# Stacking reads that go to every sixth partition instead of 16 neighbouring ones

### What is the reference?

```python
x = x + attn(layernorm(x))              # q, k: elu + 1, then rotary; softmax(q k^T / 4) v, plus a 3-tap convolution of v
x = x + xattn(ctx, layernorm(x), b, n)  # softmax(q k_mem^T / 4 + b + mask(n)) v_mem
x = x + ffn(layernorm(x))               # shared SwiGLU + top 8 of 64 experts, capacity 160
```

### Which lines change?

In `read_parts`, read j of a side filled partitions 16 j to 16 j + 15; now it fills partitions j, j + 6, j + 12, ..., j + 90. `DATA` is 96 and `TERMS` is 6. q and k are placed alike, so that the 96 rows over which the product sums are the same ones in another order. The number of reads, their order, their sources, packets and bytes are unchanged.

```diff
                     dst = (qT, kT)[side][i % 3]
                     src = stk[i % 2][side].rearrange("(h d) (a n) -> d h a n", d=D, a=3)
                     for j, name in enumerate(PART_ROWS[side]):
-                        eng.dma_start(dst[j * D:(j + 1) * D, :, :].rearrange("r (h b) n -> r h (b n)", b=2),
+                        eng.dma_start(dst[j:DATA:TERMS, :, :].rearrange("r (h b) n -> r h (b n)", b=2),
                                       src[:, :, PART[name], :]).then_inc(stacked[i % 3], 16)
```

### What did one profiled run look like?

The page is one execution under the profiler, slowest core; times in us unless marked ns, Lnnn a source line. Parts: engine busy times, 40 slices in busy tenths (PEclk is TensorE's granted clock), DMA queues, the critical chain, the costliest instruction groups (busy, mean ns, idle before and its releaser), DMA issues. The chain is left out here.

```text
span 1880.2 us, 35110 instructions
## 1 busy us (share of the span) xinstructions
PE 1615.5 (86%) x12306; PEld 1279.2 (68%) x12306; DVE 959.4 (51%) x2176; ACT 723.8 (38%) x1355; POOL 958.5 (51%) x1206
## 2 busy tenths in 40 slices
PE   4689999996778777878499995999999999999997
PEld 2355555553344444444388885999999999999997
DVE  5778888886778888887654331211121112111111
ACT  2467666665556555555333330111111111111111
POOL 5656565653325655564677771444444444444443
PEclk9889999998888888888699997999999999999999
DMA  6556555568867776675211102777777777777774
GB/s 175 93 89 103 95 94 93 86 96 149 148 116 121 140 145 119 130 108 101 100 24 46 45 24 82 249 253 245 241 262 248 235 235 251 257 245 251 257 242 127
DMA packets 136665, 287.65 MB, mean 153 GB/s; under 512 B 30404, under 2 KB 111492, under 8 KB 128228
## 3 DMA queue, kind: packets, MB, share of 16 engines
q1 hardware_dynamic: 109924, 262.41, 53.7%
q0 software_dynamic: 26624, 23.76, 7.6%
HBM read 234.79 MB, written 49.82 MB: 151 GB/s over the span
## 5 line engine op out<-in xcount | busy, mean ns | idle before, releaser
L654 ACT ACTIVATE ex<-bank 128x512 f32<-128x512 f32 x512 | 301.1, 597 | 284.2 <-PE bank L513 280.2
L784 DVE TENSOR_REDUCE nm<-bank 128x2 f32<-128x512 f32 x512 | 345.3, 683 | 118.8 <-PE bank L476 117.4
L1448 DVE TENSOR_TENSOR gTe<-bank,sge 128x480 f32<-128x480 f32 x128 | 84.1, 657 | 590.1 <-ACT sge L1424 590.1
L1336 POOL DMA_INDIRECT out<-yse,idx x128 | 184.8, 1444 | 382.5 <-DVE yse L1439 320.7
L476 PE MATMUL bank<-kT,qT 99*128 99x256 bf16 x1024 | 213.3, 292 | 156.5 <-DVE nm L784 83.7
L476 PEld LDWEIGHTS bank<-kT,qT 99*128 99x128 bf16 x1024 | 78.1, 101 | 314.3 <-DVE nm L784 139.2
L1379 PE MATMUL bank<-xgT,ew 128*128 128x160 f32 x1536 | 226.9, 305 | 20.0 <-DMA ew<-in_ew 19.4
L1379 PEld LDWEIGHTS bank<-xgT,ew 128*128 128x128 f32 x1536 | 216.2, 194 | 25.5 <-issue 23.1
L1424 ACT ACTIVATE sge<-bank 128x480 f32<-128x480 f32 x128 | 73.0, 570 | 410.1 <-PE bank L1379 410.1
L1379 PE MATMUL bank<-xgT,arena 128*128 128x160 f32 x1536 | 220.3, 300 | 1.9 <-DMA arena<-in_ew 1.7
L1379 PEld LDWEIGHTS bank<-xgT,arena 128*128 128x128 f32 x1536 | 211.0, 190 | 3.7 <-issue 3.1
(11 more groups left out here) (168 smaller groups left out, 2477.5 us busy)
## 6 DMA issues: line engine op xcount, KB each, us to landing
ew<-in_ew SPq DMA_DIRECT2D x32, 2304.0 KB, 9.0
arena<-in_ew SPq DMA_DIRECT2D x32, 2304.0 KB, 8.7
stk<-stg SPq DMA_DIRECT2D x32, 768.0 KB, 3.4
qT<-stk SPq DMA_DIRECT2D x192, 128.0 KB
kT<-stk SPq DMA_DIRECT2D x192, 128.0 KB
cx<-in_ctx SPq DMA_DIRECT2D x16, 512.0 KB, 6.5
rows<-row SPq DMA_DIRECT2D x16, 320.0 KB, 5.6
xt_dram<-xnT SPq DMA_DIRECT2D x16, 256.0 KB, 5.4
```

The lines of the kernel that those rows point to most:

```text
L654: a.activation(ex[:, h % (2 * G), :], bank[2 + h % 2][:], ACT.Exp, scale=float(D) ** -0.5)\
L784: v.tensor_reduce(nm[:, :, h], bank[h % 2][:].rearrange("p (t n) -> p t n", t=T), AX, ALU.max, negate=True).then_inc(max_found, 1)
L1336: pl.indirect_dma_start(out=y, out_offset=bass.IndirectOffsetOnAxis(ap=idx[k][:, c:c + 1].bitcast(U32), axis=0), in_=yse[par][:, c, :], in ...
```

### How fast was the old version?

| | us |
|---|---|
| median of 3 runs | 1868.67 (1863.31 to 1874.28) |
| the profiled execution | 1881.88 |
| its span | 1880.2 |

### What was expected?

TensorE's first scores of an item were taken to wait for its twelve slow reads. About 50 of 61.7 us of waits would go, 30 us kept because of VectorE: 1868.67 - 30 = 1839 us, range 1815 to 1870.

### Did it help?

Run time went down by 2.4%.

The median fell from 1866.03 us (4 runs, 1863.31 to 1874.28) to 1820.80 us (4 runs, 1819.50 to 1821.98), by 45.2 us. The ratio is 0.9757, with a 95% interval of 0.973 to 0.9783. The profiled execution after took 1821.39 us. The profiled execution of before, at 1881.88 us, lay 15.9 us above its median, so the two spans (1880.2 and 1819.7 us) differ by more than the medians do, and differences between the two traces are to be read with that in mind.

A forecast was written before the change was run, and what follows sets the result against it.

The forecast's parts named there:

- Direction and mechanism: Attention half: reads queue at few destinations (DMA share 1.15, 136 GB/s); spreading them cuts TensorE's waits; faster, chance 0.73.
- The time of the reads: One item's twelve reads: 1.5 MB takes 11.6 us at 136 GB/s, 7.1 us at an assumed 220 GB/s.
- the lower bound: SyncE's queue: issuing an item's twelve reads alone takes 5.5 us, so they cannot take less.
- the 50 us: TensorE, 60 to 900 us: with 4 to 5 us saved per item, about 50 of 61.7 us of waits go.
- the 19 waits: TensorE's first scores, 60 to 900 us: about two items in three expose their reads, by 3.2 us each, 61.7 us together.
- What VectorE takes back: Cross-attention: VectorE is busy 340.77 of 420 us, so only 30 of about 50 us are kept.
- The other side: Attention reads: scattered partitions slow each read, 12 reads taking 1 us more on all 32 items; about 1900 us, slower chance 0.06.
- rival for no change: Attention reads: 1 KB packets or the DRAM side set 136 GB/s; time stays near 1868 us, chance about a fifth.

### Why was the prediction right, and where its terms were off?

The forecast was 1839 us, 30 us faster. The kernel became 45.2 us faster (1866.03 to 1820.80 us) because the twelve reads of an item end 2.7 us sooner, and because in the first 20 of the 32 attention items TensorE's first scores waited for them. With the new placement kept but the reads held back until eleven heads of the item before were scored, the kernel took 1884.75 us, beside 1869.25 us for the kernel before; with the old placement and a quarter of the bytes left out it took 1827.82 us, beside 1872.41 us. Both times went with the landing of the reads and not with their placement.

**Direction and mechanism: right.** The prediction read the DMA share above one, at 136 GB/s, as packets queueing at few destinations, and expected TensorE's waits for the reads to go. With the same sizes and sources a packet fell from 125 to 50 ns in the mean, the reads ran at about 200 GB/s, and the waits for the reads and for the bias read behind them went from 61.7 to 8.2 us between 60 and 900 us; it had forecast that about 50 us of them go, and 53.5 did.

**The time of the reads: saved less than forecast.** The prediction assumed 220 GB/s and 4 to 5 us saved per item. Measured were 2.7 us. It took the issue time of before, 5.5 us for twelve reads, as the lower bound, and the issue itself became slower: 600 ns a read instead of 430 ns, 7.7 us for twelve. The reads now keep pace with their issue (128 KB in about 0.65 us, gaps included, is about 200 GB/s). So the 50 us came out right from a saving that was put too high, which is partly luck.

The prediction also took the 19 waits as alike, 3.2 us each. They were of two kinds. Two of the first scores before, in TensorE's timeline (start, length, in brackets the wait):

```profile
340.59 0.39 PE L476 MATMUL bank<-kT,qT 99*128 99x256 bf16 x2 [2.23 <-DMA kT<-stk]
...
492.56 0.61 PE L476 MATMUL bank<-kT,qT 99*128 99x256 bf16 x2 [5.68 <-DMA kT<-biasT]
```

Thirteen such waits between 82 and 418 us were 1.3 to 3.9 us long, 2.3 us in the mean, 29.9 us together; landing 2.7 us sooner would cover nearly all of that, and one wait of 1.0 us is left. Five between 443 and 543 us, at the last item of self-attention and the first four of cross-attention, were 5.2 to 7.6 us long, again 29.9 us together, and three with 7.2 us are left (the nineteenth, 1.9 us at 866 us, is gone). Here 2.7 us an item is not enough by itself. I put the rest down to a loop, by argument: late reads delay the item's scores, these delay the next write and the next reads, and so the waits add up. How close the landing now is to the scores two runs with the new placement show: held back until nine heads of the item before were scored, and so issued some 2 us later, the reads cost nearly nothing (1824.42 us); held back until eleven, the kernel took 60 us more than that.

**What VectorE takes back: too much, and in the wrong stage.** The prediction kept only 30 of 50 us, because VectorE was busy 340.77 of 420 us in cross-attention. But most of the waits for the reads lay ahead of that stretch. TensorE's waits of before, from 0 to 480 us:

```profile
PE bank L476 <- DMA kT<-stk: 43.9, 15, 7.6
PE bank L476 <- DVE nm L784: 7.8, 12, 2.0
PE bank L476 <- DMA kT<-biasT: 5.2, 1, 5.2
```

and from 480 to 900 us:

```profile
PE bank L476 <- DVE nm L784: 75.9, 77, 2.0
PE bank L476 <- DMA kT<-biasT: 18.9, 4, 6.1
```

Of 68.0 us of waits for the reads and the bias read, 49.1 us lay in the first stretch, where VectorE was waited for only 7.8 us. The same first stretch after the change:

```profile
PE bank L476 <- DVE nm L784: 20.3, 34, 1.8
PE bank L476 <- DMA kT<-biasT: 7.2, 3, 4.4
PE bank L476 <- DMA kT<-stk: 3.9, 2, 2.9
```

VectorE took back 12.5 us there and 14.5 us from 60 to 900 us, not 20. The stretch holds more items after the change than before; taken by items, 9.9 us of the 14.5 us came in self-attention (7.6 us before the first score of cross-attention, 17.5 us after the change). From item 20 on nothing could be gained, as the prediction's argument says of a stage held by VectorE, but there was also nothing to lose: with only items 20 to 31 changed the kernel took 1870.95 us beside 1872.41 us for the kernel before.

**A term left out: the clock.** The prediction had no term for TensorE's clock. Up to the last score of the first pass, which finds the row maxima, TensorE's waits of all kinds fell from 184.0 to 138.8 us, by 45.2 us (that this equals the fall of the median is chance), and the same 5840 matmuls were busy 690.1 us instead of 700.1 us. Together that is the 55.2 us by which this score starts earlier in the trace (886.8 and 831.6 us). In this stretch the mean granted clock rose from 0.89 to 0.92 of full speed. An example is the first item of cross-attention before: TensorE stood still from 463 to 467.8 us, and from 465 to 471 us the granted clock was 0.50, the lower of its two levels (1.2 GHz), although matmuls ran again from 467.8 us on. Over whole runs the clock went with the waits and not with the placement. The 12306 matmuls were busy 1615.5 us at a mean clock of 0.933 before and 1602.9 us at 0.947 after; with the new placement but the reads held back until eleven heads were scored it was 1628.0 us at 0.929, with the old placement and a quarter of the bytes left out 1603.5 us at 0.942. These are sums of profiled executions, of which the one before was 15.9 us above its median.

**The other side.** The prediction's way to a slower kernel, scattered rows making each read slower, did not come about in the data (12.1 us from first issue to last byte before, 9.4 us after), though issuing them did become slower (5.5 to 7.7 us). Its rival for no change, that the 1 KB packets or the DRAM side set 136 GB/s, fell with the packets at 50 ns in the same size and from the same source.

The Trainium skill, "SBUF — State Buffer", section "Door 1: The DMA port swizzle", gives 16 neighbouring partitions four ports, with about 109 GB/s as their asymptote. An estimate by the formula of that section of the Trainium skill gives eight ports for every second row of a block of 32 and 13 or 14 for every sixth. The order of these counts agrees with the packets here (125 ns for 16 neighbours against 47 to 50 ns for the other two placements), but the reads before moved 132 to 137 GB/s, above 109 GB/s, and there the measurement decides; successive reads that overlap in different rows could explain it, which no run here shows. Whether ports or plain nearness of the rows make the queue stays open too: with every second and every sixth row one issue took the same 600 ns and the reads kept pace with it, so the two placements are not told apart.

### What carries over to other kernels?

In this case DMAs into 16 neighbouring partitions showed a busy share above one (1.15) at a low rate (136 GB/s). That was the sign of packets queueing, and putting the same bytes into 16 rows that lie apart shortened each packet (125 to 50 ns). Check the issue time as well, which can become the next bound (here 600 ns a read instead of 430 ns). Ask stage by stage whether anyone waits for the landing: reads that end 2.7 us sooner were worth 2.6 us an item over items 1 to 17, where TensorE waited for them, and nothing from item 20 on, where it waited for VectorE. Look at the single waits and not only at their mean: a mean of 3.2 us stood here for waits of 2.3 and of 6 us. A delay that is added as a test shows the slack only if it is longer than the slack: two heads more took the kernel from 1824.42 to 1884.75 us.

### What did the runs show of the hardware that I had not expected?

One issue on SyncE's queue took 430 ns for a read into 16 neighbouring partitions and 600 ns for the same 128 KB into every second or every sixth partition. With 96 KB into neighbours it took 428 ns, so a quarter fewer bytes did not change it. Unrelated transfers landed sooner with the change: the 320 KB store of rows fell from 5.6 to 2.4 us and the 512 KB context load from 6.5 to 4.3 us, in medians of 16. With the old placement and a quarter of the bytes left out they took 3.1 and 4.2 us, although the packets of the reads still queued, so most of this came without the new placement.
